# Two-layer conditioning, attention and expert kernel: one numerator, one weight centring and the expert block in another order

## Chip, cores and metric

The kernel runs on all 8 cores of one Trainium2 chip. The metric is the device time of the slowest core, in microseconds. The kernel before took 89.77 us (median of 3 runs, 89.62 to 89.82).

## What is computed

The input is `x` (4 x 256 tokens x 256 channels), a side input `fside` of the same shape, and a conditioning vector of 64 numbers for each batch. Two layers follow, each of two halves with a residual, and each half takes its input through the same gate:

```python
# z(r): bidirectional decayed sums over the tokens, k = v = fside
ek, ekv = exp(min(k, 30)), exp(min(k, 30)) * v
nf, df = forward scans of ekv and ek;  nb, db = backward scans
num = nf + nb - ekv + exp(min(u + k, 30)) * v
den = df + db - ek + exp(min(u + k, 30))
z = sigmoid(r) * num / max(den, 1e-8) * (0.8 + 0.2 * tf)

x = x + attention(z(x)) @ Wo.T                    # causal, 16 heads of 16
x = x + experts(z(x))                             # below
x = x + rwkv(z(x)) @ Wo.T                         # decayed linear attention, 32 heads of 8
x = x + fp8_roundtrip(z(x)) @ weight.T

# experts: the whole sequence of a batch chooses 2 of 8 experts
gate, top = top_k(softmax(z.reshape(b, -1) @ switch_w.T + switch_b), 2)
h = gelu(z_heads @ w1[top] + b1[top])             # 16 x 16 for each of 16 channel groups
o = ((h @ w2[top] + b2[top]) * gate).sum(over the two)
out = (z + o) @ w3.T + b3
```

The four gates have their own `w` and `u`, and are numbered 0 to 3 below (`l` in the code); `z0` to `z3` are their results. `r` is the running `x` of that point. So the scans of all four layers depend on `fside` alone, and only `sigmoid(r)` waits for the half before.

## The kernel before

Two cores share one batch: each computes layers 0 to 2 for all 256 tokens and the last stages for its own 128 tokens. Channels lie on partitions, in two blocks of 128 (`k` or `kb` in the code), and tokens along the free axis, so a whole `x` is 128 x 2 x 256. Nothing is scheduled by a planner: each engine has one program written out in order, and every dependency is a semaphore, waited for with `wait_ge`. In the programs of VectorE and GpSimd `link(ins)` waits at once for the instruction's own completion, `step(ins)` only counts it, and `after(n)` waits for that count.

How the parts touched by the change stand in the programs:

- **Scans.** VectorE does them (`scan` at L875 and L877), `scans(l, m, back)` for both channel blocks, with m = 1 for the denominator and m = 0 for the numerator. Layers 1 to 3 fill VectorE's time while TensorE and ScalarE do the attention of layer 0. Their results lie in two buffers (`fwd[:, l % 2]`, `bwd[:, l % 2]`), so layer 3 overwrites layer 1's and layer 2 reuses layer 0's.
- **Sums.** For layer 1 and 3 GpSimd adds the forward and the backward scan and the own term (`layer_sum`, L324 and L326), clamps the denominator (L331), and multiplies numerator and denominator by the approximate reciprocal of ScalarE (`layer_recs`, L338 and L340). For layer 2 VectorE does the denominator (L1006 to L1009) and GpSimd the numerator (L324, L326 in `layer_sum(2, 0)`) and both products (`layer_recs(2)`). `quotient(l)` on VectorE (L1014) makes `ratio` of these products. GpSimd's own term of layer 2 (`own_values(2)`, L318) comes directly behind `layer_recs(1)`.
- **Row maxima.** VectorE takes the row maxima of the scores (L969, L977), TensorE turns them (L595), and `max_into_q` (L984) adds them to the queries. TensorE's `column_scores(1)` (L532, L538) waits for the second `max_into_q` before the mask of its last bank, and ScalarE's exponentials (L436) follow.
- **z1 and router.** `z1` (L1034) needs the sigmoid of layer 0's output and `ratio[:, 1]`. TensorE forms the router's logits from it (L700), VectorE picks the diagonal (L1046), sums it (L1048), TensorE adds over partitions (L707), and VectorE finds the two experts, gathers their weights (L1060, L1064) and spreads them into block-diagonal matrices: `bd[:, 0]` with the first weights (L1072), `bd[:, 1]` with the second weights, which are multiplied by the gates before (L1092, then L1095).
- **Experts.** TensorE multiplies z1 by `bd[:, 0]`, 512 columns for each expert (L716); ScalarE does one Gelu of 512 columns for each (L485); TensorE multiplies by `bd[:, 1]` for each channel block (L721); VectorE (L1108) and ScalarE (L489) add the bias, and `w3` (L727) follows. ScalarE loads the Gelu table before (L381) and the sigmoid table after. The sigmoids of w3's result (L492) let VectorE make `z2` (L1121).
- **Value weights.** `wvm` is the mean of `v1`'s weights over each head (L1038, L1039), `wvc` the weights less it (L1040), for TensorE's L746.
- **Last weights.** `w16` holds the fp8 weights as integers; VectorE turns them into `wbf` (L1101, L1103), for the last matmul only (L847).
- **Layer normalisation.** For each channel block VectorE runs four linked steps (L1195, L1197, L1199, L1201) to `yn`, which wait for ScalarE's `rstd`; TensorE's L838 makes the output of the last but one stage from both, and ScalarE's L520 its sigmoid.

Of the kernel before, what the change touches and what calls it, by code (L numbers as in the profile page):

```python
# [91 lines left out]
SCANS_DONE = {(1, 1): 1, (1, 0): 2, (2, 0): 3, (3, 1): 4, (3, 0): 5}  # L92
# [4 lines left out]
def build(nc, d):  # L97

    with ExitStack() as ctx:
# [196 lines left out]
        def _(pool):  # L296
# [60 lines left out]
            layer_sum(2, 0)  # L357
            layer_recs(2)
# [11 lines left out]
        def _(act):  # L370
# [118 lines left out]
            A.activation(zF[:, 1], bk(7)[:, 0:T], ACT.Identity, bias=b2s[:]).then_inc(s["experts1"], 1)  # L489
# [33 lines left out]
        def _(pe):  # L523
# [328 lines left out]
        def _(dve):  # L852
# [457 lines left out]
```

## Time and profile before

| | before |
|---|---|
| median of 3 runs | 89.77 us (89.62 to 89.82) |
| the profiled execution's own time | 89.82 us |
| its span, first to last instruction (slowest core) | 88.0 us |
| spans of the 8 cores | 87.3 to 88.0 us |
| busy: TensorE, VectorE, ScalarE, GpSimd | 71.9, 75.2, 48.9, 32.5 us |
| granted TensorE clock, mean of the slowest core | 0.987 |

The profile is one execution on the slowest core. PE is TensorE, DVE is VectorE, ACT is ScalarE, POOL is GpSimd; a "q" behind one is its sequencer. In the timeline a line gives the start, the length, the engine, the source line, the operation, what it writes and reads, and how many instructions were merged; the length of one instruction covers its start-up, so instructions that follow each other directly overlap by some 0.08 us. In brackets stands how long the engine was idle before, and what ended that. The execution's own time is 1.8 us above its span.

### The profile page before, as it was taken

How to read it: one execution, taken by the hardware profiler on the slowest of the kernel's cores; microseconds unless marked ns; L12 is line 12 of the kernel's file. 1: busy time of each engine (PE TensorE's matmuls, PEld its weight loads, DVE VectorE, ACT ScalarE, POOL GpSimd, SP SyncE). 2: the span in 40 equal slices, each digit the busy share in tenths (PEclk: the TensorE clock that was granted, in tenths of full speed). 3: DMA queues.
4: the chain of work that ended last, by engine and by line, in shares of the span. 5: the costliest groups of instructions: out<-in, count | busy, mean ns of one | idle time of the engine just before them, and what ended most of it. 6: DMA issues, size and time to landing. Idle time of an engine off the chain costs nothing.

```text
span 88.0 us, 1620 instructions; the slowest of 8 cores (87.3 to 88.0 us)
## 1 busy us (share of the span) xinstructions
PE 71.9 (82%) x597; PEld 48.3 (55%) x598; DVE 75.2 (85%) x178; ACT 48.9 (56%) x111; POOL 32.5 (37%) x34
## 2 busy tenths in 40 slices
PE   5945986999996899998988997999999959977110
PEld 1312743685564445668653671774987849867010
DVE  0089999999999959999989799699999999975870
ACT  2344177599999959987890039752120391419200
POOL 7100000000999999305996000000079602991000
PEclk9999999999999999999999999999999999999995
DMA  0569999999940000499993000000000000000001
GB/s 9 174 102 212 252 244 371 290 336 292 364 143 0 0 0 0 60 179 216 216 223 67 7 0 0 0 0 0 0 0 0 0 0 7 0 0 0 4 7 60
DMA packets 2314, 8.44 MB, mean 96 GB/s; under 512 B 386, under 2 KB 1154, under 8 KB 1794
## 3 DMA queue, kind: packets, MB, share of 16 engines
q1 hardware_dynamic: 1730, 6.10, 23.5%
q0 software_dynamic: 288, 2.10, 12.1%
q10 hardware_dynamic: 288, 0.14, 0.6%
q8 instruction: 5, 0.08, 0.4%
q14 instruction: 3, 0.02, 0.1%
HBM read 8.20 MB, written 0.13 MB: 95 GB/s over the span
## 4 chain that ended last, share of the span: by engine, by line
DVE 56%; PE 16%; ACT 13%; issue 7%; DMA 4%; DVEq 1%
DVE fwd L877 7%; DVE bwd L875 6%; ACT probs L436 4%; DMA small<-in_small 4%; DVE row_max L969 4%; DVE eu L887 4%; PE bank L807 3%; ACT L381 3%; DVE z L1034 3%; DVE probs L1116 3%; DVE row_max L977 3%; DVE zaug L1116 2%; PE bank L612 2%; DVE rest L1143 1%; ACT wmask L387 1%
## 5 line engine op out<-in xcount | busy, mean ns | idle before, releaser
L318 POOL TENSOR_TENSOR eu<-eu,fk 128x512 f32<-128x512 f32 x3 | 3.8, 1268 | 36.2 <-DVE bwd L875 19.6
L877 DVE TENSOR_TENSOR_SCAN fwd<-numbers,seq 128x256 f32<-128x256 f32 x16 | 12.6, 808 | 0.0
L387 ACT ACTIVATE wmask<-consts,numbers 128x128 f32<-128x128 f32 x32 | 9.9, 392 | 0.8 <-DVE numbers L948 0.8
L875 DVE TENSOR_TENSOR_SCAN bwd<-seq,numbers 128x255 f32<-128x255 f32 x16 | 10.2, 665 | 0.0
L324 POOL TENSOR_TENSOR fwd<-fwd,bwd 128x512 f32<-128x512 f32 x5 | 6.4, 1277 | 9.2 <-DVE bwd L875 9.2
L381 ACT ACT_TABLE_LOAD x6 | 7.7, 1283 | 1.7 <-PEq L1301 1.6
L545 PE MATMUL bank<-still 128*128 128x512 bf16 x23 | 6.6, 448 | 1.1 <-POOL still L306 1.1
L532 PE MATMUL bank<-consts_bf 128*128 128x512 bf16 x24 | 6.7, 381 | 0.6 <-DVE q_heads L984 0.4
L326 POOL TENSOR_TENSOR eu<-eu,fwd 128x512 f32<-128x512 f32 x5 | 6.9, 1379 | 0.4
L436 ACT ACTIVATE probs<-bank 128x1024 f32<-128x1024 f32 x6 | 5.8, 1022 | 0.9 <-PE bank L538 0.9
L545 PEld LDWEIGHTS bank<-still 128*128 128x128 bf16 x24 | 2.6, 112 | 4.6 <-issue 1.7
L1166 DVE TENSOR_TENSOR probs<-bank,wmask 128x1024 f32<-128x1024 f32 x4 | 4.8, 1210 | 0.0
L969 DVE TENSOR_REDUCE row_max<-bank 128x4 f32<-128x1024 f32 x4 | 4.8, 1208 | 0.0
L770 PE MATMUL bank<-rest,q_heads 32*128 32x128 f32 x64 | 4.6, 283 | 0.0
L770 PEld LDWEIGHTS bank<-rest,q_heads 32*128 32x128 f32 x64 | 3.9, 186 | 1.0 <-issue 0.7
L532 PEld LDWEIGHTS bank<-consts_bf 128*128 128x128 bf16 x24 | 2.2, 97 | 3.9 <-DVE q_heads L984 1.5
L338 POOL TENSOR_TENSOR eu<-eu,rec 128x512 f32<-128x512 f32 x3 | 4.0, 1342 | 0.4
L579 PE MATMUL bank<-z,weights 128*128 128x256 f32 x16 | 3.9, 386 | 0.2 <-DVE z L942 0.2
L892 DVE TENSOR_SCALAR numbers<-small 128x8 f32<-128x8 f32 x1 | 0.2, 171 | 4.3 <-DMA small<-in_small 4.3
L887 DVE TENSOR_SCALAR eu<-fk,small 128x256 f32<-128x256 f32 x8 | 3.7, 503 | 0.0
L479 ACT ACTIVATE sgp<-below 128x8 f32<-128x8 f32 x1 | 0.2, 208 | 6.0 <-DVE below L1069 6.0
L538 PE MATMUL bank<-q_heads,k_heads 32*128 32x256 f32 (+1 forms) x64 | 3.5, 341 | 0.0
(215 smaller groups left out, 179.2 us busy)
## 6 DMA issues: line engine op xcount, KB each, us to landing
switch<-in_switch SPq DMA_DIRECT2D x1, 2048.0 KB, 15.3
wmask<-in_own POOLq DMA_DIRECT2D x2, 1024.0 KB, 11.5
weights<-in_weights SPq DMA_DIRECT2D x1, 1280.0 KB, 18.1
weights<-in_weights SPq DMA_DIRECT2D x1, 768.0 KB, 7.1
weights<-in_weights SPq DMA_DIRECT2D x1, 512.0 KB, 9.9
consts<-in_consts SPq DMA_DIRECT2D x1, 345.0 KB, 8.1
fk<-in_fside SPq DMA_DIRECT2D x1, 256.0 KB, 3.4
x<-in_x SPq DMA_DIRECT2D x1, 256.0 KB, 3.6
```

The source lines that it names most:

```text
L324: link(G.tensor_tensor(f[:, m], f[:, m], bwd[:, l % 2, m], ALU.add))
L326: ins = G.tensor_tensor(eu[:, l, m], eu[:, l, m], f[:, m], ALU.add)
L381: A.add_instruction(mybir.InstLoadActFuncSet(name=nc.get_next_instruction_name(), act_func_set_id=which))
L387: A.activation(wmask[:, h], const("negd"), ACT.Exp, scale=lam[:, h:h + 1]).then_inc(s["wmask"], 1)
L436: A.activation(probs[:, 2 * u + rp], pair(base + 2 * rp)[:].rearrange("p (b n) -> p b n", b=2), ACT.Exp, scale=D0 ** -0.5).then_inc(s["pro ...
L532: mm(four(base + g, n), identb, mask[kind].unsqueeze(1).to_broadcast([P, 512 // n, n]), start=True, stop=False)
L545: mm(bk(at), still[:, 0:P], still[:], start=True, stop=True)
L770: last = mm(pair((4, 0)[n % 2])[:, 512 * rr + e * P:512 * rr + (e + 1) * P], kown[rows, kb], rm[rows, kb, e], start=True, stop=True, tile_ ...
L875: return V.tensor_tensor_scan(bwd[:, l % 2, m, k, 0:T - 1][:, ::-1], seq[:, m, k, 1:T][:, ::-1], decay.to_broadcast([P, T - 1]), 0.0, ALU. ...
L877: return V.tensor_tensor_scan(fwd[:, l % 2, m, k], decay.to_broadcast([P, T]), seq[:, m, k], 0.0, ALU.mult, ALU.add)
L887: last = V.tensor_scalar(eu[:, l, 0, k], fk[:, k], col(U_COL[l] + k), 30.0, ALU.add, ALU.min)
L969: V.reduce_max(wide_max(kb, rp), pair(base + 2 * rp)[:].rearrange("p (g e t) -> p g e t", g=2, e=2), axis=X).then_inc(s["max_done"], 1)
```

## The change

Seven edits, all in the engines' programs:

1. Layer 2's numerator is summed and multiplied on VectorE (three operations of 128 x 512) between `quotient(1)` and `z1`; GpSimd keeps only the product of layer 2's denominator.
2. The forward scan of layer 3's denominator: its two blocks, of which one stood ahead of z1 and one behind `quotient(2)`, both stand behind z1.
3. The value weights: mean and scaling go between the last row maximum and the second `max_into_q`, the subtraction goes behind the expert weights. So `wvc` no longer stands between z1 and the router.
4. The gates are multiplied in the instruction that spreads the second expert weights; the bias gets two small operations.
5. The experts run by channel block: four matmuls and four Gelus of 256 columns in place of two of 512, in other banks; the fill-in matmuls behind use bank 4.
6. The conversion of the last weights moves from ahead of the experts' result into the layer normalisation, behind the first block's `yn`.
7. The factor `gain` is computed behind the first two scans in place of ahead of them.

```diff
-SCANS_DONE = {(1, 1): 1, (1, 0): 2, (2, 0): 3, (3, 1): 4, (3, 0): 5}
+SCANS_DONE = {(1, 1): 1, (1, 0): 2, (3, 1): 3, (3, 0): 4}
...
             own_tokens(0)
             own_tokens(1)
-            layer_sum(2, 0)
-            layer_recs(2)
+            pool.wait_ge(s["eukv"], 3)
+            pool.wait_ge(s["rec"], 2)
+            G.tensor_tensor(eu[:, 2, 1], fwd[:, 0, 1], rec[:, 2], ALU.mult).then_inc(s["rec_used"], 1)
...
-            for k in range(TOPK):
-                act.wait_ge(s["h_full"], k + 1)
-                A.activation(gel[:, k], bk(4 + k), ACT.Gelu, bias=ew[:, k, DH:DH + 1]).then_inc(s["gel"], 1)
+            for kb in range(NB):
+                for k in range(TOPK):
+                    act.wait_ge(s["h_full"], 2 * kb + k + 1)
+                    A.activation(gel[:, k, kb * T:(kb + 1) * T], bk(4 + 2 * kb + k)[:, 0:T], ACT.Gelu,
+                                 bias=ew[:, k, DH:DH + 1]).then_inc(s["gel"], 1)
...
-            for k in range(TOPK):
-                mm(bk(4 + k), bd[:, 0, k], flat(z1[:]), start=True, stop=True).then_inc(s["h_full"], 1)
+            for kb in range(NB):
+                for k in range(TOPK):
+                    mm(bk(4 + 2 * kb + k)[:, 0:T], bd[:, 0, k], z1[:, kb], start=True, stop=True).then_inc(s["h_full"], 1)
             pe.wait_ge(s["bd2"], 1)
             for kb in range(NB):
                 for k in range(TOPK):
-                    pe.wait_ge(s["gel"], k + 1)
-                    last = mm(bk(6 + kb)[:, 0:T], bd[:, 1, k], gel[:, k, kb * T:(kb + 1) * T], start=(k == 0),
+                    pe.wait_ge(s["gel"], 2 * kb + k + 1)
+                    last = mm(bk(kb)[:, 0:T], bd[:, 1, k], gel[:, k, kb * T:(kb + 1) * T], start=(k == 0),
                               stop=(k == TOPK - 1))
...
-            keep_warm(11, 0)
+            keep_warm(11, 4)
...
-            V.tensor_scalar(gain, csum, -0.2, -0.8, ALU.mult, ALU.add)
...
             scan(0, 1, True, 0).then_inc(s["bwd_den0"], 1)
+            V.tensor_scalar(gain, csum, -0.2, -0.8, ALU.mult, ALU.add)
...
             take(1)
+            dve.wait_ge(s["in_rwkv"], 16)
+            link(V.reduce_sum(wvm[:], mat("v1").rearrange("p k (h c) -> p (k h) c", c=D1), axis=X))
+            wvm_ready = step(V.tensor_scalar(wvm[:], wvm[:], 1.0 / D1, None, ALU.mult))
             max_into_q(1)
...
+            quotient(1)
+            link(V.tensor_tensor(fwd[:, 0, 0], fwd[:, 0, 0], bwd[:, 0, 0], ALU.add))
+            dve.wait_ge(s["eukv"], 3)
+            link(V.tensor_tensor(eu[:, 2, 0], eu[:, 2, 0], fwd[:, 0, 0], ALU.add))
+            dve.wait_ge(s["rec"], 2)
+            num2 = step(V.tensor_tensor(eu[:, 2, 0], eu[:, 2, 0], rec[:, 2], ALU.mult))
             dve.wait_ge(s["num_sum1"], 1)
             dve.wait_ge(s["den_max1"], 1)
-            quotient(1)
-            scan(3, 1, False, 0)
...
-            link(V.tensor_scalar(wvm[:], wvm[:], 1.0 / D1, None, ALU.mult))
...
+            scans(3, 1, False)
             dve.wait_ge(s["lg_full"], 1)
...
             for k in range(TOPK):
-                last = V.tensor_scalar(ew[:, k, DH + 1:EB], ew[:, k, DH + 1:EB], gate[:, k:k + 1], None, ALU.mult)
-            link(last)
-            for k in range(TOPK):
-                last = V.tensor_tensor(bd[:, 1, k].rearrange("p (h c) -> p h c", h=8),
-                                       outer(ew[:, k, DH + 1:2 * DH + 1], 8), inner(const("bdm"), DH), ALU.mult)
+                last = V.scalar_tensor_tensor(bd[:, 1, k].rearrange("p (h c) -> p h c", h=8),
+                                              outer(ew[:, k, DH + 1:2 * DH + 1], 8), gate[:, k:k + 1],
+                                              inner(const("bdm"), DH), ALU.mult, ALU.mult)
             last.then_inc(s["bd2"], 1)
-            V.tensor_tensor(b2s[:], ew[:, 0, EB - 1:EB], ew[:, 1, EB - 1:EB], ALU.add).then_inc(s["b2s"], 1)
+            link(V.tensor_scalar(b2s[:], ew[:, 0, EB - 1:EB], gate[:, 0:1], None, ALU.mult))
+            V.scalar_tensor_tensor(b2s[:], ew[:, 1, EB - 1:EB], gate[:, 1:2], b2s[:], ALU.mult,
+                                   ALU.add).then_inc(s["b2s"], 1)
+            after(wvm_ready)
...
             dve.wait_ge(s["b2s"], 1)
-            dve.wait_ge(s["w16"], 1)
-            link(V.tensor_scalar(w16[:].bitcast(U16), w16[:].bitcast(U16), 0x017F, 7, ALU.bitwise_and,
-                                 ALU.logical_shift_left))
...
+            after(num2)
             quotient(2)
             V.tensor_scalar(gam2, col(GAMMA_COL, NB), -0.5, None, ALU.mult)
-            scan(3, 1, False, 1)
             scans(3, 1, True).then_inc(s["scan_done"], 1)
...
                 V.scalar_tensor_tensor(yn[:, k], rstd2[:, k], 3.0, yr[:, k], ALU.subtract,
                                        ALU.mult).then_inc(s["yn"], 1)
+                if k == 0:
+                    dve.wait_ge(s["w16"], 1)
...
```

The places on which the prediction rests, as they stand in the order of the engines' programs. **GpSimd**, behind the two transfers that add the own tokens to `wmask`; before:

```order
L318 TENSOR_TENSOR eu<-eu,fk 128x512
L352 DMA wmask<-in_own 128x2048 x2
L324 TENSOR_TENSOR fwd<-fwd,bwd 128x512
L326 TENSOR_TENSOR eu<-eu,fwd 128x512
L338 TENSOR_TENSOR eu<-eu,rec 128x512
L340 TENSOR_TENSOR eu<-fwd,rec 128x512
L360 MEMSET k_heads 128x2
L362 MEMSET vaug 128x1024
```

and now:

```order
L318 TENSOR_TENSOR eu<-eu,fk 128x512
L351 DMA wmask<-in_own 128x2048 x2
L358 TENSOR_TENSOR eu<-fwd,rec 128x512
L360 MEMSET k_heads 128x2
L362 MEMSET vaug 128x1024
```

Three of its four operations of layer 2 behind the transfers are gone. **VectorE**, from the attention's last row maximum (`row_max`) to the router's first step (`lmask`); before:

```order
L969 TENSOR_REDUCE row_max<-bank 128x2x2
L984 TENSOR_TENSOR q_heads<-q_heads,bank 128x2x256
...
L1023 TENSOR_TENSOR znrm<-bank,rden 128x128 x2
L1014 SCALAR_TENSOR_TENSOR ratio<-eu 128x512
L877 SCALAR_TENSOR_TENSOR fwd<-numbers,seq 128x256
L1034 SCALAR_TENSOR_TENSOR z<-sig,numbers,ratio 128x256 x2
L1038 TENSOR_REDUCE wvm<-weights 128x64
L1039 TENSOR_SCALAR wvm<-wvm 128x64
L1040 TENSOR_TENSOR wvc<-weights,wvm 128x512
L1046 TENSOR_TENSOR lmask<-bank,consts 128x256
```

and now:

```order
L972 TENSOR_REDUCE row_max<-bank 128x2x2
L1006 TENSOR_REDUCE wvm<-weights 128x64
L1007 TENSOR_SCALAR wvm<-wvm 128x64
L987 TENSOR_TENSOR q_heads<-q_heads,bank 128x2x256
...
L1029 TENSOR_TENSOR znrm<-bank,rden 128x128 x2
L1020 SCALAR_TENSOR_TENSOR ratio<-eu 128x512
L1034 TENSOR_TENSOR fwd<-fwd,bwd 128x512
L1036 TENSOR_TENSOR eu<-eu,fwd 128x512
L1038 TENSOR_TENSOR eu<-eu,rec 128x512
L1044 SCALAR_TENSOR_TENSOR z<-sig,numbers,ratio 128x256 x2
L880 SCALAR_TENSOR_TENSOR fwd<-numbers,seq 128x256 x2
L1050 TENSOR_TENSOR lmask<-bank,consts 128x256
```

The three numerator operations stand where one scan stood, and two scans stand where the value weights stood; the first two steps of the value weights stand ahead of `max_into_q`. **VectorE**, in the layer normalisation, now:

```order
L1204 SCALAR_TENSOR_TENSOR eu<-eu 128x128
L1208 TENSOR_SCALAR ratio<-ratio 128x512
L1210 TENSOR_SCALAR wbf<-ratio 128x512
L1198 TENSOR_TENSOR eu<-bank,eu 128x128
L1200 TENSOR_TENSOR eu<-eu 128x128
```

Before, the second block's L1195 came directly behind the first block's L1201, and the two conversions stood ahead of the experts' result (L1101, L1103).

## Rows read from the trace of the kernel before

**Rows 1.** The chain that ended last, shares of the span by engine.

```profile
DVE 56%; PE 16%; ACT 13%; issue 7%; DMA 4%; DVEq 1%
```

**Rows 2.** Timeline of GpSimd: start us, length us, engine, line, operation, shapes, count.

```profile
24.71 1.27 POOL L326 TENSOR_TENSOR eu<-eu,fwd 128x512 f32<-128x512 f32 x1
...
31.49 1.27 POOL L340 TENSOR_TENSOR eu<-eu,rec 128x512 f32<-128x512 f32 x1
32.72 1.27 POOL L318 TENSOR_TENSOR eu<-eu,fk 128x512 f32<-128x512 f32 x1
...
43.91 1.48 POOL L338 TENSOR_TENSOR eu<-eu,rec 128x512 f32<-128x512 f32 x1
45.36 1.45 POOL L340 TENSOR_TENSOR eu<-fwd,rec 128x512 f32<-128x512 f32 x1
...
46.78 0.95 POOL L362 MEMSET vaug<- 128x1024 f32 x1
...
66.96 1.27 POOL L326 TENSOR_TENSOR eu<-eu,fwd 128x512 f32<-128x512 f32 x1
...
78.33 1.31 POOL L340 TENSOR_TENSOR eu<-eu,rec 128x512 f32<-128x512 f32 x1
```

**Rows 3.** Timeline of VectorE from the row maxima to z1.

```profile
24.70 1.43 DVE L887 TENSOR_SCALAR eu<-fk,small 128x256 f32<-128x256 f32 x1
...
32.26 0.69 DVE L984 TENSOR_TENSOR q_heads<-q_heads,bank 128x512 f32<-128x512 f32 x1 [1.01 <-PE bank L595]
32.87 2.26 DVE L877 TENSOR_TENSOR_SCAN fwd<-numbers,seq 128x256 f32<-128x256 f32 x2
...
37.04 0.69 DVE L1008 TENSOR_TENSOR fwd<-eu,fwd 128x512 f32<-128x512 f32 x1
...
41.97 0.68 DVE L1014 SCALAR_TENSOR_TENSOR ratio<-eu 128x512 f32<-128x512 f32 x1
...
44.77 2.32 DVE L1034 SCALAR_TENSOR_TENSOR z<-sig,numbers,ratio 128x256 f32<-128x256 f32 x2 [0.44 <-ACT sig L473]
```

**Rows 4.** Timeline of TensorE: second column scores, router.

```profile
33.32 1.15 PE L538 MATMUL bank<-q_heads,k_heads 32*128 32x256 f32 x16
...
45.73 1.07 PE L700 MATMUL bank<-switch,z 128*32 128x256 f32 x16 [0.27 <-DVE z L1034]
47.15 1.07 PE L700 MATMUL bank<-switch,z 128*32 128x256 f32 x16 [0.35 <-DVE z L1034]
...
49.48 0.39 PE L707 MATMUL bank<-lgr,consts 128*128 128x8 f32 x2 [0.20 <-DVE lgr L1048]
```

**Rows 5.** Timeline of ScalarE: exponentials, reciprocal of layer 2.

```profile
34.69 3.86 ACT L436 ACTIVATE probs<-bank 128x1024 f32<-128x1024 f32 x4
...
40.65 0.63 ACT L392 ACTIVATE rec<-rec 128x512 f32<-128x512 f32 x1
```

**Rows 6.** Timeline of VectorE: expert weights, z2, and a small scaling.

```profile
54.02 0.37 DVE L1092 TENSOR_SCALAR ew<-ew,gate 128x17 f32<-128x17 f32 x2
...
56.29 0.48 DVE L1108 TENSOR_SCALAR rec<-bank,b2s 128x256 f32<-128x256 f32 x1 [0.65 <-PE bank L721]
...
59.12 0.85 DVE L1121 SCALAR_TENSOR_TENSOR k_heads<-sig,numbers,ratio 128x256 f32<-128x256 f32 x2
...
67.13 0.21 DVE L1155 TENSOR_SCALAR numbers<-numbers,small 128x1 f32<-128x1 f32 x1
```

**Rows 7.** Timeline of ScalarE: the two Gelus, the sigmoids of w3's result.

```profile
53.70 1.49 ACT L485 ACTIVATE probs<-bank,ew 128x512 f32<-128x512 f32 x2
...
58.43 0.91 ACT L492 ACTIVATE sig<-bank,small 128x256 f32<-128x256 f32 x2 [0.89 <-PE bank L727]
```

**Rows 8.** Timeline of VectorE: layer normalisation.

```profile
77.34 1.18 DVE L1201 SCALAR_TENSOR_TENSOR eu<-eu 128x128 f32<-128x128 f32 x1
...
80.01 0.29 DVE L1197 TENSOR_TENSOR eu<-eu 128x128 f32<-128x128 f32 x1 [1.13 <-ACT eu L514]
```

**Rows 9.** Timeline of ScalarE: the last table load, ahead of the last sigmoids.

```profile
80.26 1.28 ACT L381 ACT_TABLE_LOAD   x1
```

More of the change, by code:

```diff
@@ L488, in _ @@
             act.wait_ge(s["e_full"], 2)
-            A.activation(zF[:, 1], bk(7)[:, 0:T], ACT.Identity, bias=b2s[:]).then_inc(s["experts1"], 1)
+            A.activation(zF[:, 1], bk(1)[:, 0:T], ACT.Identity, bias=b2s[:]).then_inc(s["experts1"], 1)
             for k in range(NB):
@@ L763, in rwkv_scores @@
                     if n == 0:
-                        pe.wait_ge(s["gel"], 2)
+                        pe.wait_ge(s["gel"], 4)
                     else:
@@ L1010, in _ @@
             scans(2, 0, False)
-            scans(2, 0, True).then_inc(s["scan_done"], 1)
+            after(step(scans(2, 0, True)))
             def quotient(l):
@@ L1035, in _ @@
                                        ALU.mult).then_inc(s["z1"], 1)
-            dve.wait_ge(s["in_rwkv"], 16)
-            link(V.reduce_sum(wvm[:], mat("v1").rearrange("p k (h c) -> p (k h) c", c=D1), axis=X))
-            link(V.tensor_scalar(wvm[:], wvm[:], 1.0 / D1, None, ALU.mult))
-            V.tensor_tensor(wvc[:].rearrange("p k (h c) -> p (k h) c", c=D1),
-                            mat("v1").rearrange("p k (h c) -> p (k h) c", c=D1), inner(wvm[:], D1),
-                            ALU.subtract).then_inc(s["wvc"], 1)
+            scans(3, 1, False)
             dve.wait_ge(s["lg_full"], 1)
@@ L1091, in _ @@
             for k in range(TOPK):
-                last = V.tensor_scalar(ew[:, k, DH + 1:EB], ew[:, k, DH + 1:EB], gate[:, k:k + 1], None, ALU.mult)
-            link(last)
-            for k in range(TOPK):
-                last = V.tensor_tensor(bd[:, 1, k].rearrange("p (h c) -> p h c", h=8),
-                                       outer(ew[:, k, DH + 1:2 * DH + 1], 8), inner(const("bdm"), DH), ALU.mult)
-            last.then_inc(s["bd2"], 1)
-            V.tensor_tensor(b2s[:], ew[:, 0, EB - 1:EB], ew[:, 1, EB - 1:EB], ALU.add).then_inc(s["b2s"], 1)
-            dve.wait_ge(s["b2s"], 1)
-            dve.wait_ge(s["w16"], 1)
-            link(V.tensor_scalar(w16[:].bitcast(U16), w16[:].bitcast(U16), 0x017F, 7, ALU.bitwise_and,
-                                 ALU.logical_shift_left))
-            V.tensor_scalar(wbf[:].rearrange("p k o -> p (k o)"), w16[:].bitcast(F16), 256.0, None,
-                            ALU.mult).then_inc(s["wbf"], 1)
+                last = V.scalar_tensor_tensor(bd[:, 1, k].rearrange("p (h c) -> p h c", h=8),
+                                              outer(ew[:, k, DH + 1:2 * DH + 1], 8), gate[:, k:k + 1],
+                                              inner(const("bdm"), DH), ALU.mult, ALU.mult)
+            last.then_inc(s["bd2"], 1)
+            link(V.tensor_scalar(b2s[:], ew[:, 0, EB - 1:EB], gate[:, 0:1], None, ALU.mult))
+            V.scalar_tensor_tensor(b2s[:], ew[:, 1, EB - 1:EB], gate[:, 1:2], b2s[:], ALU.mult,
+                                   ALU.add).then_inc(s["b2s"], 1)
+            after(wvm_ready)
+            V.tensor_tensor(wvc[:].rearrange("p k (h c) -> p (k h) c", c=D1),
+                            mat("v1").rearrange("p k (h c) -> p (k h) c", c=D1), inner(wvm[:], D1),
+                            ALU.subtract).then_inc(s["wvc"], 1)
+            dve.wait_ge(s["b2s"], 1)
             dve.wait_ge(s["in_offset"], 16)
@@ L1107, in _ @@
             dve.wait_ge(s["e_full"], 1)
-            V.tensor_scalar(zF[:, 0], bk(6)[:, 0:T], b2s[:], None, ALU.add).then_inc(s["experts0"], 1)
+            V.tensor_scalar(zF[:, 0], bk(0)[:, 0:T], b2s[:], None, ALU.add).then_inc(s["experts0"], 1)
+            after(num2)
             quotient(2)
             V.tensor_scalar(gam2, col(GAMMA_COL, NB), -0.5, None, ALU.mult)
-            scan(3, 1, False, 1)
             scans(3, 1, True).then_inc(s["scan_done"], 1)
@@ L1202, in _ @@
                                        ALU.mult).then_inc(s["yn"], 1)
+                if k == 0:
+                    dve.wait_ge(s["w16"], 1)
+                    link(V.tensor_scalar(w16[:].bitcast(U16), w16[:].bitcast(U16), 0x017F, 7, ALU.bitwise_and,
+                                         ALU.logical_shift_left))
+                    V.tensor_scalar(wbf[:].rearrange("p k o -> p (k o)"), w16[:].bitcast(F16), 256.0, None,
+                                    ALU.mult).then_inc(s["wbf"], 1)
             dve.wait_ge(s["rec_used"], 3)
```

3 lines of the change are left out of this document (1 added, 2 removed).

## Prediction, made before the run

> **What bounds the kernel now.** I read the chain that ended last first: VectorE holds 56% of the span, TensorE 16%, ScalarE 13% [rows 1]. So the first question of each edit is whether it takes time out of VectorE's program, the second whether VectorE is waited for at that place. Then I read the timelines of the engines side by side, since one thing in them is not plain from sums: VectorE's lengths jump where GpSimd works. A scaling of 128 x 256 took 1.43 us from 24.70 while GpSimd ran an addition from 24.71 to 25.98; the pair of scans at 32.87 took 2.26 where two such scans need some 1.2, with GpSimd busy until 33.99; and the two halves of z1 took 2.32 us from 44.77, where GpSimd's products ended at 45.39 and 46.81 [rows 2, 3]. TensorE started its two halves of the router 0.34 us behind each of these ends, at 45.73 and 47.15, after idling for each [rows 4]. The reader is to see a lock: an operation that reads two operands in SBUF, or a large scaling, stands until GpSimd's addition or product is over, and then ends after little more than its own data. Operations that read PSUM show none of it: L984 took 0.69 us with GpSimd busy [rows 2, 3].
>
> **Step 1, z1.** Removed: GpSimd's sum, own term and product, so the two products at 43.91 and 45.36 that held z1 are gone. Added: three operations of 128 x 512 on VectorE. Unlinked, one costs 0.69 less 0.08 of start-up, 0.6; linked, 0.69 + 0.03 = 0.72 [rows 3]. The one product GpSimd keeps starts when the reciprocal of layer 2 ends, at 41.28 [rows 5], and runs to about 42.65; `quotient(1)`, ready at 41.97 [rows 3], is held till then and ends some 0.55 later, 43.2 (a held operation needs about its 512 elements; z1's halves of 256 ended 0.28 behind GpSimd). Then 0.6 + 0.72 + 0.72 gives 45.25, and z1's first half ends 0.4 later, at 45.65, the second at 46.05. TensorE begins the router at 45.7. From there each half takes 1.0, and L707 starts 2.13 behind the second half's start (47.15 to 49.28, since it idled 0.20 before 49.48) [rows 4]. So L707 stands at 45.7 + 3.1 = 48.8 in place of 49.48: 0.7 gained. The two scans behind z1 (1.2 us, to 47.25) end ahead of the logits at 47.75, so they cost nothing. `wvc` no longer stands there; it was worth nothing beyond this, as TensorE's own work (two halves and L692) allows no earlier L707. If a scan were longer than thought, 0.5 us of cover remain.
>
> **Step 2, the value weights' mean.** The reduction and its scaling go into VectorE's idle 1.01 us ahead of L984, 31.25 to 32.26 [rows 3]. A reduction of 512 elements takes no more than the 0.69 of an addition of 512, so it is over by 31.94, and unheld the scaling ends near 32.15: cost 0. But GpSimd's L340 runs from 31.49 to 32.76 [rows 2]. The scaling of 128 x 64 is not in the trace beside GpSimd's work. Its bounds: like the scaling of 128 x 1 at 67.13, which took 0.21 within GpSimd's L326 from 66.96 (free), or like that of 128 x 256 (held to GpSimd's end) [rows 2, 3, 6]. I take held, since 64 columns are a stream like 256 and one number is none. The Trainium skill (SBUF — State Buffer, Who interferes with whom) says that a `tensor_scalar` may use both port pairs of VectorE, and then waits for GpSimd's whole instruction; its condition is on the operands and would exempt one column, not 64. By that rule the sum is my forecast, by the row of 128 x 1 it is the first rival's 89.0.
> Held: the scaling ends at 32.8, `max_into_q` behind it at 33.45 in place of 32.95, 0.5 late. TensorE's L538 ends at 34.95 in place of 34.47 [rows 4]; ScalarE's exponentials had begun at 34.69 [rows 5], so they start 0.33 late, the last pair of them, whose scores stand behind L538 on TensorE, up to 0.5. I take 0.4 for all that follows: attention, reciprocal, GpSimd's product, z1. VectorE's own scans behind L984 lose about 0.1, as they were held until 33.99 anyway. L707 is then at 49.15: steps 1 and 2 together gain **0.35** (0.7 free; 0.25 if all of 0.5 comes through).
>
> **Step 3, gates and experts.** VectorE worked from 54.02 to 55.64 (L1108 began at 56.29 after 0.65 without work) and then read the offset, which takes about that 0.65 and bounds L1108 as much as TensorE does [rows 6]. Removed from this stretch: two scalings (0.37), two spreads replaced by two of their kind, two conversions. Added: the gated spreads (0.6 for two, ending 54.65), two small linked operations for the bias (0.3), `wvc` (0.6): 55.55. L1108 gains 0.1 (at the least 0, at the most 0.25). The four Gelus: two of 512 took 1.49 from 53.70; a ScalarE operation of 128 x 256 takes 0.91 for two at L492, so four take 1.8 and end at 55.5, 0.3 later [rows 7]. The table load behind them (1.28) [rows 9] then ends at 56.8, but w3's second half needs `experts1` only at 57.7, and the second weights are applied to block 0 from 54.65, so this costs nothing. Its cover is 0.4 us. The first sigmoid moves with L1108 from 58.43 to 58.33 [rows 7].
> VectorE then has one scan less between `quotient(2)` and z2: it was ready for z2 at 59.12 and would now be at 58.5. What is late next is the second sigmoid, 59.25 in place of 59.34. z2's second half began at 59.51 and can now begin at 59.3: **0.2** gained in all of step 3, and from there VectorE works back to back through ten mixing operations and more, so what it gains there it keeps. The fill-in matmuls behind w3 are only 0.1 earlier than before, but TensorE's r1 behind them is not read until those mixing operations are over. Bounds 0.1 and 0.5.
>
> **Step 4, the last weights.** Two conversions of 128 x 512 enter behind the first block's `yn`, which was held itself (1.18 us from 77.34) [rows 8]. At 78.5 GpSimd holds the pair again, 78.33 to 79.64 [rows 2]. Free, the two cost 0.65, which the idle 1.13 us ahead of 80.01 covers [rows 8]. Held, the first ends at 79.8, the second at 80.1, the linked L1195 at 80.35, so L1197 comes at 80.4 in place of 80.01. TensorE's output is 0.4 late. ScalarE's last sigmoids wait for it and for the table load that ends at 81.54 [rows 9]; the second `yn` came some 0.9 behind 80.01 (three linked operations) and the first output's two matmuls need some 0.4 more, so about 0.2 of cover lies there. So the end loses **0.2** (0 to 0.4).
>
> **Step 5, `gain`.** It moves by two scans on the same engine: one 0.08 goes ahead of them, one comes behind. 0.
>
> **Sum.** 0.35 + 0.2 - 0.2 = 0.35 off the profiled execution's own 89.82, which stands 0.05 above the median of 89.77: **89.4 us**. A measurement of this kernel tells some 0.2% (0.18 us) from no change.
>
> **Rivals.**
> - *The scaling of `wvm` is free* (or slips in between GpSimd's L338 and L340). Then z1 gains 0.7: 89.0 to 89.05. For it: the 128 x 1 row. Against: the 128 x 256 row. 0.17.
> - *No measurable change*: z2 gains nothing, as a Gelu of 256 costs more than I take or the second sigmoid binds fully, and the last weights cost 0.4. 0.35 - 0.05 - 0.35 leaves 0 to 0.1 of gain: 89.7. Each part is within my bounds, together they are unlikely. 0.17.
> - *Slower: GpSimd wins twice.* If the scaling does not get in at 32.76 and GpSimd goes straight on with L318, it is held until 33.99 [rows 2]. Then L984 ends at 34.7, 1.75 late; 1.7 reaches z1, and the sum is 0.7 - 1.7 + 0.2 - 0.2 = 1.0 slower, 90.8. It turns the sign once the hold lasts over 0.4 us beyond 32.76. Against it: z1's first half did get in between L338 and L340 [rows 2, 3]. 0.06.
> - *Slower: a fill holds VectorE.* GpSimd's MEMSET of 0.95 us now falls at 43, amid the numerator. If it held an operation there, z1 would be 0.95 later: 90.3. Against it: the second half of z1 ended at 47.09 within the MEMSET of 46.78 [rows 2, 3]. 0.03; a further 0.03 for what I do not see.
> - *The change does not do what it says*: the order above shows all of it on the engines; no chance beyond the last.
>
> **Numbers.** My forecast (89.15 to 89.6) has 0.54, the free scaling 0.17, no change 0.17, slower 0.12. Of my forecast's range only its upper edge touches 0.2%; so faster 0.70, same 0.18, slower 0.12. The range reaches from the free scaling with a good tail, 88.95, to the end of the no-change case, 89.8, and leaves out the two slower ones and a little below: some 0.17.
>
> **What would show it.** In the profile after: the `wvm` scaling at 31.9 with a length near 0.9 (free: 0.2; GpSimd twice: 2.1); z1 as two plain 0.47 with nothing held, the first ending near 46.0, and L707 near 49.15; the three numerator operations at 0.69 each; four Gelus in 1.8 us with TensorE never idle for the last two; z2 beginning right behind the second sigmoid; the first conversion at 78.2 with a length of over 1 us and L1197 of the second block with no idle before it. The forecast is wrong if z1 comes later than 46.3, or if the tail from the state's matmuls to the end grows by more than 0.4.

## The result, and the profile after

The changed kernel took 89.0 us (median of 6 runs) where the kernel before took 89.69: a ratio of 0.9918, 95% interval 0.9895 to 0.994. That is 0.7 us faster (0.5 to 0.9); the prediction was 89.4, some 0.35 faster, with a range of 88.95 to 89.8. The direction held, and so did the range, at its lower edge. One of the six runs was in a slower state (90.58 us): the ratio leaves such runs out, as do the spans and the distances from them below, and without it the median is 88.91, just outside the range. Two terms of the sum were too small, and the experiments below find which.

| | before | after |
|---|---|---|
| median | 89.69 us | 89.0 us |
| profiled execution: time / largest span of its 8 cores | 89.82 / 88.0 us | 89.1 / 87.0 us |
| L707, now L709 (router, sum over partitions) | 49.48 | 48.89 |
| z2 begins (L1121, now L1124) | 59.12 | 58.13 |
| first operation behind the last sigmoids (L1210, now L1219) | 81.87 | 81.08 |

The two executions do not stand at the same place when the work begins: the first row maximum starts at 21.98 before and at 21.87 after, mostly because the first input landed earlier (VectorE's first instruction starts at 4.33 and at 4.25). Against that mark L709 came 0.48 us earlier (27.50 to 27.02), z2 0.88 (37.14 to 36.26), and the operation behind the last sigmoids 0.68 (59.89 to 59.21). So 0.48 was gained up to the router, 0.40 in the expert block, and 0.20 was given back at the end. All times "behind the mark" below are counted this way.

In the timeline of VectorE of the changed kernel, where `wvm`, `ratio` and `z` (z1) answer to [rows 3]:

```profile
31.07 0.67 DVE L1006 TENSOR_REDUCE wvm<-weights 128x64 f32<-128x512 f32 x1
31.77 0.94 DVE L1007 TENSOR_SCALAR wvm<-wvm 128x64 f32<-128x64 f32 x1
32.63 0.67 DVE L987 TENSOR_TENSOR q_heads<-q_heads,bank 128x512 f32<-128x512 f32 x1
33.23 1.79 DVE L880 TENSOR_TENSOR_SCAN fwd<-numbers,seq 128x256 f32<-128x256 f32 x2
...
42.24 1.22 DVE L1020 SCALAR_TENSOR_TENSOR ratio<-eu 128x512 f32<-128x512 f32 x1
43.38 0.68 DVE L1034 TENSOR_TENSOR fwd<-fwd,bwd 128x512 f32<-128x512 f32 x1
44.09 0.69 DVE L1036 TENSOR_TENSOR eu<-eu,fwd 128x512 f32<-128x512 f32 x1
44.82 0.69 DVE L1038 TENSOR_TENSOR eu<-eu,rec 128x512 f32<-128x512 f32 x1
45.43 0.87 DVE L1044 SCALAR_TENSOR_TENSOR z<-sig,numbers,ratio 128x256 f32<-128x256 f32 x2
46.22 1.26 DVE L880 TENSOR_TENSOR_SCAN fwd<-numbers,seq 128x256 f32<-128x256 f32 x2
...
54.34 0.69 DVE L1104 TENSOR_TENSOR wvc<-weights,wvm 128x512 f32<-128x512 f32 x1
55.39 0.48 DVE L1111 TENSOR_SCALAR rec<-bank,b2s 128x256 f32<-128x256 f32 x1 [0.36 <-PE bank L724]
...
58.13 0.88 DVE L1124 SCALAR_TENSOR_TENSOR k_heads<-sig,numbers,ratio 128x256 f32<-128x256 f32 x2 [0.41 <-ACT sig L494]
...
77.46 1.35 DVE L1208 TENSOR_SCALAR ratio<-ratio 128x512 uint16<-128x512 uint16 x1
78.84 0.29 DVE L1210 TENSOR_SCALAR wbf<-ratio 128x512 bf16<-128x512 f16 x1
79.05 0.28 DVE L1198 TENSOR_TENSOR eu<-bank,eu 128x128 f32<-128x128 f32 x1
79.37 0.29 DVE L1200 TENSOR_TENSOR eu<-eu 128x128 f32<-128x128 f32 x1
```

and in GpSimd's:

```profile
31.39 1.27 POOL L339 TENSOR_TENSOR eu<-eu,rec 128x512 f32<-128x512 f32 x1
...
41.65 1.26 POOL L358 TENSOR_TENSOR eu<-fwd,rec 128x512 f32<-128x512 f32 x1 [5.78 <-ACT rec L392]
...
42.89 0.94 POOL L362 MEMSET vaug<- 128x1024 f32 x1
...
77.34 1.31 POOL L339 TENSOR_TENSOR eu<-eu,rec 128x512 f32<-128x512 f32 x1
```

The reader is to lay the two over each other. The scaling L1007 has a length of 0.94 and ends at 32.71, just behind GpSimd's 32.66: held, as forecast. `ratio` has 1.22 where it had 0.68, and ends behind GpSimd's 42.91. The three numerator operations are plain, although a MEMSET ran from 42.89 to 43.83 beside them. z1's two halves take 0.87 where they took 2.32. And the first conversion of the last weights takes 1.35 where it took 0.29; it ends at 78.81, behind GpSimd's 78.65. The Trainium skill (SBUF — State Buffer, Who interferes with whom) says that an operation with two inputs in SBUF contends with a GpSimd instruction that reads SBUF and not with one that only writes it; by that rule, the MEMSET beside L1034 agrees (0.68 long).

TensorE and ScalarE show what became of it:

```profile
45.96 1.93 PE L702 MATMUL bank<-switch,z 128*32 128x256 f32 x32 [0.29 <-DVE z L1044]
47.82 1.13 PE L694 MATMUL bank<-zT,weights 128*128 128x256 f32 x4
48.89 0.39 PE L709 MATMUL bank<-lgr,consts 128*128 128x8 f32 x2
...
54.09 1.99 PE L724 MATMUL bank<-probs,bd 128*128 128x256 f32 x8 [0.21 <-DVE bd L1096]
55.93 1.99 PE L730 MATMUL bank<-rec,weights 128*128 128x256 f32 x8
57.76 2.54 PE L547 MATMUL bank<-still 128*128 128x512 bf16 x11
```

```profile
34.90 4.01 ACT L436 ACTIVATE probs<-bank 128x1024 f32<-128x1024 f32 x4 [0.20 <-PE bank L540]
...
40.87 0.63 ACT L392 ACTIVATE rec<-rec 128x512 f32<-128x512 f32 x1
...
53.09 1.57 ACT L486 ACTIVATE probs<-bank,ew 128x256 f32<-128x256 f32 x4
```

The router's 32 matmul records are now one piece, with no wait between the halves [rows 4], and L709 follows L694 without a gap. From L724 the timeline shows no gap of TensorE either: 54.09 to 57.92, experts and w3. So that stretch begins when `bd` is there; what VectorE's L1111 adds to it is found with e4 below.

### The profile page after: what moved, and what is told of

Same layout as the page of the kernel before. It is cut to its first block, busy times and chain, and to the rows that moved or that the text cites. A ratio compares the mean times of both kernels' runs of the same rounds, so it can differ in the third digit from the quotient of the medians.

```text
span 86.8 us, 1633 instructions; the slowest of 8 cores (86.7 to 87.0 us)
## 1 busy us (share of the span) xinstructions
PE 72.7 (84%) x602; PEld 49.4 (57%) x602; DVE 76.1 (88%) x180; ACT 49.3 (57%) x113; POOL 27.8 (32%) x31
## 4 chain that ended last, share of the span: by engine, by line
DVE 64%; PE 17%; issue 6%; ACT 5%; DMA 4%; DVEq 1%
DVE fwd L880 7%; DVE bwd L878 6%; DVE row_max L972 5%; DMA small<-in_small 4%; DVE eu L890 4%; DVE probs L1169 3%; DVE probs L1119 3%; DVE row_max L980 3%; PE bank L540 3%; DVE zaug L1119 2%; PE bank L724 2%; PE bank L702 2%; PE bank L614 2%; DVE eu L1204 2%; PE bank L730 2%
## 5 line engine op out<-in xcount | busy, mean ns | idle before, releaser
L880 DVE TENSOR_TENSOR_SCAN fwd<-numbers,seq 128x256 f32<-128x256 f32 x16 | 11.0, 710 | 0.0
L547 PE MATMUL bank<-still 128*128 128x512 bf16 x24 | 7.7, 488 | 1.1 <-POOL still L306 1.1
L324 POOL TENSOR_TENSOR fwd<-fwd,bwd 128x512 f32<-128x512 f32 x4 | 5.1, 1280 | 4.5 <-DVE bwd L878 4.5
L326 POOL TENSOR_TENSOR eu<-eu,fwd 128x512 f32<-128x512 f32 x4 | 5.1, 1271 | 0.3
L581 PEld LDWEIGHTS bank<-z,weights 128*128 128x128 f32 x16 | 2.9, 189 | 1.1 <-DVE z L945 0.6
L540 PE MATMUL bank<-k_heads,q_heads 32*128 32x256 f32 (+1 forms) x64 | 3.5, 341 | 0.0
```

The lines of the kernel that those rows point to most:

```text
L540: last = mm(four(base + g, n)[:, b], left(rows, e, c), right(rows, e, c), start=False, stop=(b == len(blocks) - 1), tile_position=(32 * g, 0))
L547: mm(bk(at), still[:, 0:P], still[:], start=True, stop=True)
L581: last = mm(bk(at)[:, 0:T], mat(name + "0")[:, k, o * P:(o + 1) * P], z0[:, k], start=(k == 0), stop=(k == NB - 1))
L880: return V.tensor_tensor_scan(fwd[:, l % 2, m, k], decay.to_broadcast([P, T]), seq[:, m, k], 0.0, ALU.mult, ALU.add)
```

## The experiments

Each is an edit of the changed kernel. The runs came in three groups, each on one chip with the kernel before beside them. The times scatter more than the work does: over these runs the time stood 1.74 to 2.98 us above the largest of the eight spans (median 1.8 for the kernel before, 2.0 for the others). So the table gives, beside the ratio of times to the kernel before, the median over the runs of the largest span, and three places of the profiled execution behind the mark.

| kernel | ratio, 95% interval | largest span | L709 | z2 | behind the last sigmoids |
|---|---|---|---|---|---|
| before | 1 | 87.9, 87.9, 87.8 | 27.50 | 37.14 | 59.89 |
| e0_changed | 0.9922, 0.9891 to 0.9953 | 87.1 | 27.03 | 36.28 | 59.23 |
| e1_fold | 0.9942, 0.9916 to 0.9969 | 86.8 | 26.73 | 36.01 | 58.97 |
| e2_gates_apart | 0.9979, 0.9956 to 1.0002 | 87.4 | 27.03 | 36.49 | 59.45 |
| e3_gelu_by_expert | 0.9957, 0.9931 to 0.9982 | 87.35 | 27.03 | 36.32 | 59.29 |
| e4_conversions_early | 1.0007, 0.9982 to 1.0032 | 87.7 | 27.02 | 37.09 | 59.86 |
| e5_numerator_gpsimd | 1.0015, 0.9987 to 1.0043 | 87.5 | 27.44 | 36.68 | 59.65 |
| e6_conversions_gaps | 0.9902, 0.9885 to 0.9918 | 86.8 | 27.02 | 36.27 | 59.04 |
| e7_fold_gaps | 0.9906, 0.9882 to 0.993 | 86.55 | 26.70 | 35.95 | 58.72 |
| e8_product_behind | 0.9845, 0.9826 to 0.9864 | 86.2 | 26.39 | 35.64 | 58.41 |
| e9_fold_gaps_again | 0.9886, 0.9852 to 0.9919 | 86.5 | 26.71 | 35.97 | 58.74 |
| e10_changed_again | 0.9924, 0.9904 to 0.9945 | 87.1 | 27.03 | 36.28 | 59.24 |

The changed kernel's places agree to 0.03 us over its three profiles, and those of the eight cores of one profiled execution to 0.06, in every kernel. So a difference of 0.1 in them is one, where the times can't tell it. The times agree with the places in direction but not in size: beside e0, the ratio of e2 says 0.5 us, that of e4 0.8 and that of e5 0.8, where the last place says 0.2, 0.6 and 0.4 and the largest span 0.3, 0.6 and 0.4. The sizes below are those of the places; what the times add to them stays open.

**The changed kernel beside the others (e0).**

> The changed kernel once more, so that the parts below have it beside them on one chip. Both theories: about 0.7 us under the kernel before (ratio near 0.992), the router's sum over partitions (L709) near 48.9 us, the experts' result (L1111) near 55.4, z2 (L1124) near 58.1.

It came as expected: 0.9922, L709 at 48.94, L1111 at 55.45, z2 at 58.19.

**The scaling ahead of `max_into_q` (e1).**

```diff
-            link(V.reduce_sum(wvm[:], ...))
-            wvm_ready = step(V.tensor_scalar(wvm[:], wvm[:], 1.0 / D1, None, ALU.mult))
+            wvm_ready = step(V.reduce_sum(wvm[:], ...))
...
-            V.tensor_tensor(wvc[:]..., mat("v1")..., inner(wvm[:], D1), ALU.subtract).then_inc(s["wvc"], 1)
+            V.scalar_tensor_tensor(wvc[:]..., inner(wvm[:], D1), -1.0 / D1, mat("v1")..., ALU.mult,
+                                   ALU.add).then_inc(s["wvc"], 1)
```

> The scaling of the value weights' mean is gone from ahead of max_into_q and folded into the subtraction (one operation with a factor of -1/8), so nothing there can be held by GpSimd's product. Theory (the hold of 0.94 us makes the second column scores 0.45 late, and 0.3 of that reaches z1): L987 starts near 32.15 instead of 32.63, z1 near 45.1, L709 0.3 earlier at 48.6, the whole 0.3 us faster than the changed kernel (88.4 to 88.7 where that has 88.9). Rival (VectorE's own numerator is what z1 waits for, and the late attention is hidden behind it): L987 earlier, but z1 and L709 where they were, 0 to 0.1 us.

VectorE's timeline of this kernel:

```profile
31.11 0.67 DVE L1006 TENSOR_REDUCE wvm<-weights 128x64 f32<-128x512 f32 x1
32.20 0.69 DVE L987 TENSOR_TENSOR q_heads<-q_heads,bank 128x512 f32<-128x512 f32 x1 [0.42 <-PE bank L597]
```

The reduction alone fits, with 0.42 idle behind it, and L987 comes 0.47 earlier. L709 came 0.30 earlier, z2 0.27, the largest span is 0.3 smaller: by the places the hold cost the change 0.3 us, as the theory says, and the rival falls. The times of this kernel don't show it (its ratio is above that of e0, with intervals that overlap): they stood up to 2.9 above the span. In the pair e9 and e10, where the gain is in e9 together with e6's, the medians do (88.35 and 88.94), while the intervals of the ratios still overlap.

**The gates (e2).** The gates are multiplied in two operations ahead of the spreads, as in the kernel before (its lines L1092 to L1098).

> The gates are multiplied into the second weights first, in operations of their own, as in the kernel before; all else as changed. Theory (from the block diagonal on, TensorE works without a gap to w3's result, so what bd[:, 1] gains the end gains): TensorE's second expert matmuls start 0.27 later, near 54.35, z2 0.27 later, the whole 0.2 to 0.3 us slower than the changed kernel. Rival (the prediction's own account, in which L1111 hangs on VectorE's queue and the reading of the offset, not on TensorE): L1111 later by 0 to 0.1, the whole 0 to 0.1 us.

z2 came 0.21 later, the largest span grew by 0.3, the ratio went from 0.9922 to 0.9979 (0.5 us). TensorE's second expert matmuls wait 0.51 for `bd` instead of 0.21:

```profile
54.61 1.99 PE L724 MATMUL bank<-probs,bd 128*128 128x256 f32 x8 [0.51 <-DVE bd L1099]
```

The theory holds in the main: the gated spread is on the path, and the prediction's account, by which the whole would lose 0.1 at the most, falls. But L724 came 0.31 later behind the mark (32.22 to 32.53) and z2 only 0.21; the 0.1 between them is found with e4.

**The expert halves (e3).**

```diff
-            for kb in range(NB):
-                for k in range(TOPK):
-                    act.wait_ge(s["h_full"], 2 * kb + k + 1)
-                    A.activation(gel[:, k, kb * T:(kb + 1) * T], bk(4 + 2 * kb + k)[:, 0:T], ACT.Gelu, ...)
+            for k in range(TOPK):
+                act.wait_ge(s["h_full"], k + 1)
+                A.activation(gel[:, k], bk(4 + k), ACT.Gelu, ...)
...
-                    pe.wait_ge(s["gel"], 2 * kb + k + 1)
+                    pe.wait_ge(s["gel"], k + 1)
```

(and the first matmuls likewise, 512 columns for each expert).

> The experts run by expert again, two matmuls and two Gelus of 512 columns; the gates stay in the block diagonal. Theory: the second Gelu ends near 54.6, just when TensorE comes to the second expert of block 0 (54.09 plus two matmuls of 0.25), and the table load ends 0.1 earlier, so nothing moves: 0, at most 0.1 us slower. Rival (the halves are what lets block 0 start early): block 0's sum waits 0.2 to 0.5 us for the second Gelu and the whole is 0.2 to 0.4 us slower.

z2 came 0.04 later and the operation behind the last sigmoids 0.06; TensorE's L721 (L724 in the changed kernel) took 2.12 instead of 1.99, the wait for the second Gelu:

```profile
53.10 1.49 ACT L485 ACTIVATE probs<-bank,ew 128x512 f32<-128x512 f32 x2
54.61 1.28 ACT L381 ACT_TABLE_LOAD   x1
```

So by the trace the halves are worth 0.05 us. The median of its largest span (87.35) is 0.25 above e0's, with two runs at 88.0 and 88.1; whether that belongs to the halves stays open.

**The conversions ahead of the experts' result (e4).**

```diff
             dve.wait_ge(s["b2s"], 1)
+            dve.wait_ge(s["w16"], 1)
+            link(V.tensor_scalar(w16[:]..., 0x017F, 7, ALU.bitwise_and, ALU.logical_shift_left))
+            V.tensor_scalar(wbf[:]..., 256.0, None, ALU.mult).then_inc(s["wbf"], 1)
             dve.wait_ge(s["in_offset"], 16)
...
-                if k == 0:
...
```

> The two conversions of the last weights stand ahead of the experts' result again (behind the value weights' subtraction), all else as changed. Theory (the offset is read once the first conversion is over, and the reading takes 0.85 us from there; without the conversions it lies beside the subtraction): L1111 starts near 56.2 instead of 55.4, z2 0.7 to 0.8 later, and the end, freed of the held conversion, gives 0.2 back: 0.45 to 0.6 us slower than the changed kernel. Rival (the prediction's account: 0.65 of work leaves and 0.6 of subtraction comes, both in series with the reading): 0.6 later at L1111, TensorE hides 0.3 of it, 0.1 slower in all.

z2 came 0.81 later, and the end gave 0.18 back: 0.63 slower at the last sigmoids, largest span 0.6 above e0's. VectorE's timeline and, from its source line, the reading of the offset:

```profile
54.59 0.68 DVE L1104 TENSOR_TENSOR wvc<-weights,wvm 128x512 f32<-128x512 f32 x1
55.20 0.28 DVE L1109 TENSOR_SCALAR ratio<-ratio 128x512 uint16<-128x512 uint16 x1
55.51 0.29 DVE L1111 TENSOR_SCALAR wbf<-ratio 128x512 bf16<-128x512 f16 x1
56.46 0.48 DVE L1116 TENSOR_SCALAR rec<-bank,b2s 128x256 f32<-128x256 f32 x1 [0.65 <-PE bank L724]
```

```profile
L1114 DVEq TENSOR_LOAD <-offset x1: 552/552/552, 55.5 to 55.5; - x1
L1114 DVEq FUSED_REGOPS  x1: 219/219/219, 56.1 to 56.1; - x1
```

In the changed kernel the same reading is at

```profile
L1109 DVEq TENSOR_LOAD <-offset x1: 548/548/548, 54.5 to 54.5; - x1
L1109 DVEq FUSED_REGOPS  x1: 219/219/219, 55.0 to 55.0; - x1
L1109 DVEq SEQ_ASSERT  x1: 35/35/35, 55.3 to 55.3; - x1
```

and in the kernel before, where the two conversions were its last work (L1103 ends at 55.64), at

```profile
L1106 DVEq TENSOR_LOAD <-offset x1: 547/547/547, 55.4 to 55.4; - x1
L1106 DVEq SEQ_ASSERT  x1: 35/35/35, 56.2 to 56.2; - x1
```

In these kernels the queue goes into the reading when the last wait ahead of it is over, while the engine still works. Behind a linked conversion that is 55.5; behind the bias alone it is 54.5, while the engine subtracts until 55.03. So the reading, some 0.9 us to the next operation, lies beside the subtraction. The prediction had put the two in series, although the kernel before had its reading begin at 55.4, beside the second conversion.

Which of the two L1111 waits for, the reading or TensorE, is a close thing. The matmuls of its channel block are the first four records of L724; a window that ends behind them gives, for the changed kernel and for e2:

```profile
54.09 1.13 PE L724 MATMUL bank<-probs,bd 128*128 128x256 f32 x4 [0.21 <-DVE bd L1096]
```

```profile
54.61 1.13 PE L724 MATMUL bank<-probs,bd 128*128 128x256 f32 x4 [0.51 <-DVE bd L1099]
55.78 0.48 DVE L1111 TENSOR_SCALAR rec<-bank,b2s 128x256 f32<-128x256 f32 x1 [0.55 <-PE bank L724]
```

In e2 L1111 starts 0.04 behind the end of the four (55.74). In the changed kernel it starts 0.17 behind it (55.22 and 55.39), right behind the reading's last step at 55.3: there the reading ended last, by some 0.1. That is the 0.1 by which e2's z2 was less late than its `bd`; w3's eight records (L730) take 1.99 in the changed kernel and 1.92 in e2. An earlier reading could give it back; no run tried that. The kernel before is like the changed one: the four end at 56.11, L1108 starts at 56.29. The brackets name TensorE in all of them; in e4 it had been done for 0.98 us (55.48 and 56.46).

**The numerator on GpSimd (e5).** `layer_sum(2, 0)` and the numerator's product stand on GpSimd again, ahead of the denominator's product.

> Layer 2's numerator is summed and multiplied on GpSimd again, all else as changed. Theory (GpSimd's additions and products hold quotient(1) and both halves of z1): z1's first half ends near 46.5 instead of 45.9, L709 near 49.4 instead of 48.9, 0.4 to 0.6 us slower than the changed kernel. Rival (what z1 gained came from the scan and the value weights moved away, not from GpSimd): z1 earlier than in the changed kernel, as three operations of VectorE are gone: 0.3 or more faster.

```profile
42.06 1.52 DVE L1023 SCALAR_TENSOR_TENSOR ratio<-eu 128x512 f32<-128x512 f32 x1
44.89 1.71 DVE L1042 SCALAR_TENSOR_TENSOR z<-sig,numbers,ratio 128x256 f32<-128x256 f32 x2 [1.32 <-ACT sig L476]
```

z1 is held (1.71 for its halves, GpSimd's last product ends at 45.92) and L709 comes 0.41 later, z2 0.40, the largest span 0.4 above e0's. VectorE idles 1.32 us ahead of z1, so three operations fewer on it gained nothing; the rival falls.

**The conversions in idle gaps (e6).** The first conversion behind the two scans ahead of the router's first step, the second behind `lgr`; none in the layer normalisation.

> The first conversion goes into VectorE's idle 0.48 us ahead of the router's first step, the second into the 0.48 us it idles for L709; none is left in the layer normalisation, and GpSimd has nothing to do there. Theory: both take 0.3 and hide, L1200 of the second block comes 0.35 earlier, of which ScalarE's table load leaves 0.2: 0.15 to 0.25 us faster than the changed kernel. Rival (the held conversion at the end is covered by the table load): 0.

```profile
77.67 0.29 DVE L1204 TENSOR_TENSOR eu<-bank,eu 128x128 f32<-128x128 f32 x1
79.08 0.29 DVE L1206 TENSOR_TENSOR eu<-eu 128x128 f32<-128x128 f32 x1 [1.13 <-ACT eu L516]
```

The idle 1.13 us is back [rows 8], L709 and z2 stand where they were, and the operation behind the last sigmoids came 0.19 earlier, the largest span 0.3 smaller: the held conversion had cost 0.2.

**Both (e7), and the product behind z1 (e8).** e7 has the edits of e1 and e6.

> The folded scaling and the conversions in the router's gaps together. Theory: the two gains add, as they lie in different places: 0.45 to 0.55 us faster than the changed kernel, 1.1 to 1.3 us (1.3%) faster than the kernel before. Rival (one of the gains hides the other, or both were nothing): under 0.25 us faster than the changed kernel.

The places moved by the sum: 0.33 at z2 and 0.51 behind the last sigmoids, the largest span by 0.55. The time did not: 0.9906 is 0.14 us under e0's ratio, what the rival had said. So it was run again in the third group beside the changed kernel, with one more kernel: z1 in e7 still waited for VectorE's numerator, so e8 puts its last operation behind z1. The conversions stand elsewhere in e8 too, so it differs from e7 in two things: the first one is behind `lgr`, the second behind the backward scans ahead of z2.

```diff
-            link(V.tensor_tensor(eu[:, 2, 0], eu[:, 2, 0], fwd[:, 0, 0], ALU.add))
-            dve.wait_ge(s["rec"], 2)
-            num2 = step(V.tensor_tensor(eu[:, 2, 0], eu[:, 2, 0], rec[:, 2], ALU.mult))
+            num_sum = step(V.tensor_tensor(eu[:, 2, 0], eu[:, 2, 0], fwd[:, 0, 0], ALU.add))
...
+            after(num_sum)
+            dve.wait_ge(s["rec"], 2)
+            num2 = step(V.tensor_tensor(eu[:, 2, 0], eu[:, 2, 0], rec[:, 2], ALU.mult))
             scans(3, 1, False)
```

> The kernel with the folded scaling and the conversions away from the end, and the numerator's product behind z1, where it has until quotient(2); the first conversion behind lgr, the second ahead of z2. Theory (z1 waits for VectorE's three numerator operations, not for the sigmoid): z1 starts 0.4 earlier than with fold and gaps, then behind the sigmoid; TensorE's router 0.3 earlier, L709 and z2 0.2 to 0.3 earlier, the largest span 86.2 to 86.4. Rival (the product only changes places with other work of VectorE, which then is late for lmask or z2): L709 or z2 where they were, the span unchanged at 86.5.

> The folded scaling and the conversions in the router's gaps once more, to compare directly with the changed kernel and the one with the product behind. Theory: the largest span 0.5 us under the changed kernel's, near 86.5; the time 0.3 to 0.5 us under its. Rival: the time equal to that of the changed kernel within 0.15 us.

> The changed kernel once more on the same chip as the two before: largest span near 87.1, time 88.8 to 89.1 us.

e9 had a median of 88.35 us against 88.94 for e10, and its places are e7's within 0.02. e8 has the smallest span (86.2) and the lowest ratio (0.9845), but its median of 88.46 is not below that of e9 and the intervals of the two ratios overlap, so by their times the two can't be told apart. By the places they can: L709 and z2 come 0.32 and 0.33 ahead of e9, as the theory says. Its z1 waits for the sigmoid:

```profile
43.87 0.69 DVE L1035 TENSOR_TENSOR eu<-eu,fwd 128x512 f32<-128x512 f32 x1
44.84 0.88 DVE L1041 SCALAR_TENSOR_TENSOR z<-sig,numbers,ratio 128x256 f32<-128x256 f32 x2 [0.29 <-ACT sig L473]
45.64 0.68 DVE L1046 TENSOR_TENSOR eu<-eu,rec 128x512 f32<-128x512 f32 x1
```

## The prediction, point by point

- **Step 1, z1.** The mechanism was right: GpSimd's reads held z1, and with them gone VectorE's numerator sets it. e5 shows the numerator's move to be worth 0.41 within the change. The term for TensorE's stretch, 3.1 us from the router's start to L709, was too long: it measured 2.93 (45.96 to 48.89), as the two halves, run as one piece, take 1.86 and not 2.0, and L709 starts 0.06 before L694 is over.
- **Step 2, the scaling.** Held, 0.94 us where 0.9 was forecast; L987 ended 0.46 late where 0.5 was. The exponentials began 0.32 late against the mark (forecast 0.33), and the reciprocal of layer 2 ended 0.33 late where 0.4 was taken. e1 puts the whole at 0.3. Steps 1 and 2 together were worth 0.48. The prediction wrote 0.35, but its own terms give less: 48.8 and 0.4 make 49.2, which is 0.28 ahead of 49.48. Of the 0.20 between 0.28 and 0.48, 0.17 is the stretch above, and 0.03 an earlier start of the router (24.09 behind the mark; 46.1 in the forecast, which is 24.12).
- **Step 3, gates and experts.** Here the prediction failed in a mechanism, not only in a size. It had VectorE work to 55.64 and read the offset after that: the reading was seen, but put behind the engine's work in series, so that L1111 gained 0.1, at the most 0.25. Measured against the mark, L1111 starts 0.79 earlier (34.31 to 33.52), of which 0.48 came from above: 0.31 is its own. The reading began behind the bias and beside the subtraction (e4: without that z2 is 0.81 later), and `bd` came 0.3 earlier with it: with `bd` late again (e2) about half of what z2 gained is left, with the reading late (e4) nothing. z2 gained 0.40 and not 0.2: 0.32 with the sigmoids (L492, now L494: 36.45 to 35.65 behind the mark, 0.48 of it from above), and the rest as VectorE has one scan less ahead of z2, which the prediction had right. The cover of 0.4 us claimed for the Gelus held: four took 1.57 (forecast 1.8), and e3 shows the halves to be worth some 0.05.
- **Step 4, the last weights.** Right: held, 1.35 long, L1200 against the mark 0.53 ahead where z2 was 0.88 ahead; the sigmoids' cover left 0.20 of loss, the forecast 0.2. e6 gives it back (0.19).
- **Step 5, `gain`.** 0, as forecast: from VectorE's first instruction to the first row maximum it is 17.65 us before and 17.62 after; no run was made for it alone.
- **The rivals.** The free scaling would have given 89.0 as well, the number that was measured; the trace shows that it was not free, so this time came by another way. The range reached down to 88.95 for this rival's sake: that the result fell inside it is luck. The sum of the rival without a change does not come out either: 0.35, nothing and a loss of 0.4 leave 0.05 slower, not 0 to 0.1 faster. GpSimd did not win twice: L1007 got in between its two instructions (32.66 and 32.62), as z1 did before. The MEMSET held nothing.

The sum by what was measured: 0.48 + 0.40 - 0.20 = 0.68, against 0.35 + 0.2 - 0.2 forecast; the ratio of the times says 0.7.

## What to carry to other kernels

Where VectorE and GpSimd work side by side, price an operation of VectorE by where GpSimd's reads lie at that moment: here a scaling of 64 columns in an idle gap cost 0.3 us of the whole, and folded into a later operation nothing. The reading of a number into a register began here when the last wait ahead of it in the queue was over, not when the engine was free: look for it in the queue's rows, put plain work and not a linked one directly ahead of it, and it hides. And when brackets name a releaser, ask whether it had been done before; here they named TensorE where the reading ended last.

## What the runs showed of the hardware that was not expected

- The reading of one number from SBUF into VectorE's register took some 0.9 us from its start to the next operation (54.5 to 55.39 in the changed kernel, 55.4 to 56.29 in the kernel before, 55.5 to 56.46 in e4), and in the changed kernel ran beside the engine's 0.69 us of subtraction.
- The time stood 1.74 to 2.98 us above the largest span, and more than 2.3 in several runs of the changed and the edited kernels, in none of those of the kernel before. No run here tells why.
- TensorE's last four matmuls took 0.59 us in the profiled execution of the changed kernel and 0.40 in that of the kernel before. The windows over them show a granted clock of 0.50 (1.2 GHz) and of 1.00 (2.4 GHz), after TensorE had waited 2.6 us for `qbf` in both; first after, then before, with busy times in us:

```profile
83.50:84.10 0.60, 0.57 (x4) 0.34 (x4) 0.48 (x3) 0.00 (x0) 0.00 (x0) 0.50 0.00 0
```

```profile
84.30:84.70 0.40, 0.39 (x4) 0.23 (x4) 0.40 (x3) 0.00 (x0) 0.00 (x0) 1.00 0.00 0
```

The columns are the stretch, its length, the busy times of TensorE, its weight loads, VectorE, ScalarE and GpSimd, the granted clock and the DMA share. The lower level fell on 2 of the 8 cores after and on 4 of them before, so it belongs to neither kernel; it took some 0.2 us from the core that had it.
